# Causal attention: the score mask moves from TensorE matmuls into VectorE's row maxima, and ScalarE empties the value sums

**Profiler page.** How to read it: one execution, slowest core, us unless ns; L and a number is a source line. 1 busy time by engine, 2 the same in 40 slices (tenths; PEclk the granted TensorE clock), 3 DMA queues, 4 the chain that set the end, 5 groups by cost and what they waited for, 6 DMA issues and landing times. The chain is left out here.

```text
span 2756.2 us, 38461 instructions
## 1 busy us (share of the span) xinstructions
PE 2451.9 (89%) x14146; PEld 1559.5 (57%) x14146; DVE 1474.8 (54%) x3735; ACT 948.8 (34%) x1630; POOL 873.2 (32%) x909
## 2 busy tenths in 40 slices
PE   6898989659999995669999999999997758999998
PEld 3444444436666763336666666666654645666675
DVE  5999999722222225446777666776662452222221
ACT  4565566401101010205555455554444550110100
POOL 2566767721111111224233342333311261111111
PEclk9999999769999998869999999999999658999999
DMA  9000100123233224185666656666540742322321
GB/s 272 16 32 35 36 32 32 48 102 134 94 108 119 95 95 140 63 130 93 122 111 109 116 105 119 109 111 106 102 77 25 274 156 72 126 96 99 121 93 51
DMA packets 224167, 274.24 MB, mean 99 GB/s; under 512 B 20679, under 2 KB 203717, under 8 KB 224018
## 3 DMA queue, kind: packets, MB, share of 16 engines
q1 hardware_dynamic: 206790, 236.21, 35.9%
q0 software_dynamic: 12592, 33.26, 3.3%
q10 hardware_dynamic: 4636, 2.79, 0.4%
HBM read 180.04 MB, written 92.67 MB: 99 GB/s over the span
## 5 line engine op out<-in xcount | busy, mean ns | idle before, releaser
L1959 DVE TENSOR_REDUCE b_mneg<-b_p_s 128x1 f32<-128x512 f32 (+3 forms) x1024 | 416.3, 481 | 58.9 <-PE b_p_s L2131 58.9
L1833 ACT ACTIVATE b_pt<-b_p_t 128x512 f32<-128x512 f32 (+1 forms) x512 | 340.0, 703 | 255.6 <-PE b_p_t L2143 255.6
L2130 PE MATMUL b_p_s<-b_ks,b_qs 96*128 96x512 bf16 (+3 forms) x1024 | 240.4, 310 | 24.5 <-DMA b_ks<-parts 23.5
L2142 PE MATMUL b_p_t<-b_qs,b_ks 99*128 99x512 bf16 (+3 forms) x1024 | 232.9, 302 | 7.9 <-ACT b_pt L1833 7.1
L1017 PE MATMUL m_p_h<-m_xeT,m_w 128*128 128x512 f32 x512 | 224.3, 596 | 4.9 <-DMA m_w<-in_L_ffn_w 4.9
L1026 PE MATMUL m_p_y<-m_w,m_hT 128*128 128x256 f32 x1024 | 225.0, 380 | 1.6 <-issue 1.0
L1468 PE MATMUL n_p_y<-n_w,n_hT 128*128 128x256 f32 x1024 | 225.0, 380 | 1.5 <-issue 0.8
L1459 PE MATMUL n_p_h<-n_xeT,n_w 128*128 128x512 f32 x512 | 224.6, 597 | 0.9 <-DVE n_xeT L1353 0.9
L1026 PEld LDWEIGHTS m_p_y<-m_w,m_hT 128*128 128x128 f32 x1024 | 193.2, 190 | 31.0 <-issue 5.4
L1468 PEld LDWEIGHTS n_p_y<-n_w,n_hT 128*128 128x128 f32 x1024 | 193.2, 190 | 30.9 <-issue 5.2
L1178 POOL DMA_INDIRECT out_x<-n_ye,n_dest x64 | 63.0, 985 | 409.8 <-DVE n_ye L1368 403.1
(11 more groups left out here) (389 smaller groups left out, 4451.0 us busy)
## 6 DMA issues: line engine op xcount, KB each, us to landing
m_w<-in_L_ffn_w SPq DMA_DIRECT2D x32, 1024.0 KB, 8.5
n_w<-in_L_ffn_w SPq DMA_DIRECT2D x32, 1024.0 KB, 8.4
parts<-b_qp SPq DMA_DIRECT2D x16, 1536.0 KB, 6.0
b_qs<-parts SPq DMA_DIRECT2D x192, 128.0 KB, 4.7
b_ks<-parts SPq DMA_DIRECT2D x192, 128.0 KB, 7.3
rows<-a_zero SPq DMA_DIRECT2D x16, 520.0 KB, 11.6
m_xe<-rows SPq DMA_DIRECT2D x16, 520.0 KB
n_xe<-rows SPq DMA_DIRECT2D x16, 520.0 KB, 3.6
```

The costliest lines, as they stand in the source:

```text
L1833: nc.scalar.activation(pt[:, g, lo:hi], p_t[:, :, :].rearrange("p a n -> p (a n)")[:, lo:hi], ACT.Exp).then_inc(exp_ev, 1)
L1959: red = lambda i, src: V.tensor_reduce(to(i), src, AX.X, ALU.max, negate=True)
L2130: mm(p_s[:, m, lo:hi], query(i), keys(i), start=True, stop=False, skip_group_check=True)
L2142: mm(p_t[:, bank, lo:lo + SEQ - j * P], key(j), queries(j), start=True, stop=False, skip_group_check=True)
```

**Timings so far.**

| | before |
|---|---|
| time, median of 3 runs | 2759.06 us (2758.54 to 2761.58) |
| the profiled execution, its time and its span | 2757.93 us, 2756.2 us |
| TensorE busy, over the span | 2451.9 us (89%) |
| VectorE busy | 1474.8 us (54%) |
| ScalarE busy | 948.8 us (34%) |
| from 1400 to 1500 us, inside the causal attention: TensorE, VectorE, ScalarE busy | 98.67, 68.25, 50.25 us |
| granted TensorE clock there, as a share of full speed | 1.00 |

**Reference program.**

```python
scores = jnp.einsum('bhqd,bhkd->bhqk', Q, K) / scale
causal = jnp.triu(jnp.ones((l, l), bool), 1)
scores = jnp.where(causal[None, None], -1000000000.0, scores)
scores = scores * head_gates[:, :, None, None]
attn = jax.nn.softmax(scores, axis=-1)
out = jnp.einsum('bhqk,bhkd->bhqd', attn, V)
```

**Patch.** The mask becomes a row of 512 float32 columns, zero but for the triangle in its last 128, and VectorE adds its last n columns to a block of n scores in the same instruction that reduces the block: the sum, times -1, is reduced by the minimum. That instruction also writes its elementwise result, to a scratch tile `junk` in bfloat16. TensorE's four mask matmuls for the scores of a head go; those for the weights stay. The copy of the value sums goes from VectorE to ScalarE, behind the exponentials of the first head of the next group (behind all of them for the last group).

```diff
-        mask_s = sb("mask_s", [P, P], BF16)
+        mask_s = sb("mask_s", [P, SEQ])
+        junk = sb("junk", [P, 2, WIDTH], BF16)
...
-            aff(mask_s[:, :], ALU.is_ge, MASKED, 0, -1, 1).then_inc(const, 1)
+            aff(mask_s[:, SEQ - P:], ALU.is_ge, MASKED, 0, -1, 1).then_inc(const, 1)
...
+                def sums_out(j):
+                    act.wait_ge(pv_ps, HG * (k - 2) + j + 2)
+                    nc.scalar.copy(flat(oT[:, bass.ds(j, 1), :]), p_p[:, 0, :]).then_inc(ot_ok, 1)
...
+                            if g == 0 and j:
+                                sums_out(j - 1)
+                    sums_out(HG - 1)
...
-                def sums_out(j):
-                    dve.wait_ge(pv_ps, HG * (k - 2) + j + 2)
-                    V.tensor_copy(flat(oT[:, bass.ds(j, 1), :]), p_p[:, 0, :]).then_inc(ot_ok, 1)
-
-                if s or t:
-                    for j in range(HG - 1):
-                        if s:
-                            for g in range(GH):
-                                maxima(k, par, GH * j + g)
-                        if t:
-                            sums_out(j)
                 if s:
-                    for g in range(GH):
-                        maxima(k, par, GH * (HG - 1) + g)
-                if s:
+                    for h in range(HEADS):
+                        maxima(k, par, h)
...
-                if t:
-                    sums_out(HG - 1)
             def maxima(k, par, h):
...
-                red = lambda i, src: V.tensor_reduce(to(i), src, AX.X, ALU.max, negate=True)
+                spot = {3: 0, 2: 512, 0: 896, 1: 1024}
+
+                def red(i, src):
+                    n = (i + 1) * P
+                    return V.tensor_tensor_reduce(junk[:, h % 2, spot[i]:spot[i] + n], src, mask_s[:, SEQ - n:], -1.0, -MASKED, ALU.add, ALU.min, to(i))
+
+                wait(dve, smax, first)
                 dve.wait_ge(s_ps, first + 1)
...
-                        mm(p_s[:, m, lo:hi], query(i), keys(i), start=True, stop=False, skip_group_check=True)
-                        last = mm(p_s[:, m, hi - P:hi], ident_b[:, :], mask_s[:, :], start=False, stop=True, skip_group_check=True)
+                        last = mm(p_s[:, m, lo:hi], query(i), keys(i), start=True, stop=True, skip_group_check=True)
```

**After the run.** Change in run time: +0.31%.

| | before | after |
|---|---|---|
| time, median of 7 runs each | 2761.95 us (2758.54 to 2764.13) | 2770.68 us (2763.41 to 2776.83) |
| ratio, 95% interval | | 1.0031 (1.0018 to 1.0043) |
| the profiled execution, its time and its span | 2757.93 us, 2756.2 us | 2770.68 us, 2769.0 us |
| TensorE, VectorE, ScalarE busy from 1400 to 1500 us | 98.67, 68.25, 50.25 us | 98.10, 65.06, 52.12 us |

The account below looks back on a forecast made before the run. The prediction took VectorE and ScalarE's freeing of banks, not TensorE alone, to bound the heads. Accumulator reads (58 us) and ScalarE's copy (14 us) bounded the loss; +44 us was taken, giving 2803 us, range 2758 to 2828.

Parts of the forecast that it names:

- the sign: Whole kernel: slower, at chance 0.78, against faster 0.14 and within 0.2% 0.08.
- a sum of 14 to 58 us of loss: Whole kernel: +14 us from ScalarE's copy if the accumulator reads hide, up to +58 us; +44 us taken.
- TensorE's relief counted as almost nothing: Second attention: four mask matmuls fewer save 0.24 us a head, some 61 us if TensorE alone set the pace; almost none counted.
- The reads of the accumulator, 0.32 us a head: VectorE's reductions, second attention: four reads of 0.08 us a head; three heads delay value sums about 0.9 us a group, 58 us.
- the term that carried the forecast: VectorE's accumulator reads ahead of the value sums: about 0.9 us a group, over 64 groups 58 us.
- that lower end: Whole kernel: about +14 us, from ScalarE's copy, if the accumulator reads hide.
- ScalarE's copy, 0.3 us in three groups of four: ScalarE, between exponentials: a copy of about 0.55 us in a 0.29 us gap, about 14 us in all if reads hide.
- behind a slower VectorE it hides itself: ScalarE's added copy, second attention: hidden if VectorE is slower, instead of costing about 14 us.
- VectorE's freed copy of 0.69 us: VectorE, second attention: the removed copy lay in 1.41 us of idle time, so removing it frees nothing.

Follow-up runs that it names:

- run 25: Not a label but part of "run 25 times more": the kernel before, unchanged, run 25 times more beside the experiments; median 2763.52 us.

**Why the forecast had the sign and not the size.**

The forecast was 2803 us, 44 us above the kernel before, taken from a sum of 14 to 58 us of loss; measured were 8.7 us. The main cause of the loss is that TensorE's saving is worth almost nothing, since TensorE waits for two readers to free its banks, while the change made both readers a little slower: VectorE reduces a head in 1.65 us from start to start instead of 1.61 us, and ScalarE has a copy more. Three numbers show it, of a step (one pass of the loop over sequences): without the mask matmuls alone it took 57.17 us (57.27 before), with VectorE adding the mask as well 57.64 us, with the whole change 57.68 us.

**TensorE's relief counted as almost nothing: right.** The forecast said that the heads are held by VectorE and by the refill of the weight banks behind ScalarE, at about 1.6 us each, and not by TensorE. The four matmuls taken out alone changed the time by a factor of 0.9998 (0.9988 to 1.0007). With both readers cut to half their columns, the last heads of a group followed each other at 1.33 us and a step fell to 52.72 us; cutting VectorE alone left 57.47 us, cutting ScalarE alone 57.13 us. So the time that TensorE saved turned into waits: from 1250 to 2000 us 27.9 us became 83.6 us for VectorE, and 20.3 us became 41.5 us for ScalarE.

The two holds were not equal, which the forecast left open. Without the mask matmuls and without a copy on ScalarE, a group of four heads took 9.03 us with plain reductions and 9.03 us with adding reductions of half the columns, so the weight banks alone set it; it took 9.11 us once VectorE added the mask over whole blocks. So it is the adding of the mask that made VectorE the later of the two.

**The reads of the accumulator, 0.32 us a head: the step that failed.** The forecast found an accumulating operation of 0.41 us with a read of 0.08 us behind it, and added the read to VectorE's time for every block, 0.9 us in a group of four heads. The two traces show that the read is not added: it starts 0.61 us after a reduction of 512 columns, and the next reduction starts with it. A head went from 1.61 to 1.65 us, by 0.04 us and not by 0.32 us. No run tells whether the read, the second operand or the written result takes these 0.04 us. TensorE meets three heads of that before the value sums, 0.12 us, and a group shows 0.08 us of it (9.03 us with the relief alone, 9.11 us with the adding maxima as well); that the rest vanishes because the weight banks were the later hold before is an inference from these numbers. The maxima also end later, so that TensorE waits longer for them at the start of the next step: 4.4 us instead of 2.6 us over 13 steps, 0.14 us each. Four groups of 0.08 us and those 0.14 us make 0.46 us, and the two steps differ by 57.64 - 57.17 = 0.47 us.

That the kernel became slower, as forecast, is therefore in part luck: the term that carried the forecast was about ten times too large (0.9 us a group against 0.08 us). With the reads at nothing the same sum left 14 us, for the copy on ScalarE, and that lower end was the nearer one.

The trace of the kernel before held the answer, in a row that the forecast left out. Timeline of VectorE, first attention:

```profile
503.72 0.22 DVE L549 SCALAR_TENSOR_TENSOR a_e<-a_p_s,a_e 128x64 f32<-128x64 f32 x1
503.87 0.08 DVE L549 DVE_READ_ACCUMULATOR a_e<-a_p_s,a_e 128x1 f32 x1
503.87 0.55 DVE L540 SCALAR_TENSOR_TENSOR a_e<-a_p_s,a_e 128x384 f32<-128x384 f32 x1
...
516.82 0.69 DVE L562 TENSOR_TENSOR a_pay<-a_p_o,a_pay 128x512 f32<-128x512 f32 x1
```

Here, too, read and next operation start at the same 503.87. The row that was used, an operation at 516.39 with its read at 516.73, had a successor that started at 516.82, just as the read ended, which is consistent with a paid read and does not show one.

The Trainium skill, "VectorE: DVE Perf Modes", section "Two Vector instructions with no wait between them", says that an operation that writes out its accumulator is two instructions, and the trace agrees. The same page, section "The DRAIN you can't avoid", says that the next operation does not start until the pipe is empty, and for operations that are not held refers to the section just named; here the next one starts 0.61 us into one of 0.68 us, as the page has it for operations that are not held.

**ScalarE's copy, 0.3 us in three groups of four: mis-sized.** The forecast set 0.55 us of copy against a gap of 0.29 us and carried the rest to the end of the group. Moved alone, the copy delayed the second head by 0.13 us, and by the last head 0.06 us were left; a step grew by 0.23 us, not by 0.9 us, and a group with a copy took 9.13 us, one without 9.06 us. Between two starts on ScalarE the copy took 0.47 us rather than its length of 0.59 us, and the next pair then ran on without its usual pause. A group with a copy takes 9.13 us with plain, with adding and with halved reductions alike, so the copy and the adding reductions run side by side and do not add up: beside the slower reductions the copy added 0.04 us a step, and the forecast's "behind a slower VectorE it hides itself" held nearly. VectorE's freed copy of 0.69 us bought nothing, as forecast: it had lain in idle time.

**What stays open.** 15 steps of 0.41 us are 6.2 us of the 8.7 us between the medians. The rest is no more than the spread of single runs (2763.41 to 2776.83 us after): the kernel before, run 25 times more beside the experiments, has a median of 2763.52 us, 1.6 us above that of its seven runs. The two traces are also apart by 1.2 us in the step that has reductions alone (67.16 us before, 68.35 us after) and by 2.0 us in the step behind it (54.99 and 56.99 us). Of these 3.2 us, two kernels with plain reductions show 1.9 us (the mask matmuls out: 67.48 and 56.56 us) and 2.3 us (the copy moved: 67.53 and 56.88 us) as well, so most of them do not come from the adding reductions; what they come from stays open.

**What to carry to other kernels.**

Count an engine's operations from start to start, not by adding their lengths: an extra instruction in the trace, like the accumulator's read, may lie wholly inside time that was paid already, and a row where its successor had nothing else to wait for settles that. Taking work from the busiest engine pays only if the engines that empty its buffers have room: here TensorE was 98.67% busy, two readers stood within 0.1 us of each other as the pace of a head, and 0.24 us of saved matmuls a head were worth 0.10 us for 16 heads. Moving work onto a reader that stands so close to the hold made it the hold, for 0.04 us a head. Where two engines wait side by side, their delays do not add up: the later one counts.

**What was not expected of the hardware.**

Adding a second tensor from SBUF and writing a result to it beside the accumulator costs VectorE little against a plain reduction from PSUM: 0.68 to 0.69 us for 512 columns, with the next start 0.61 us later, against 0.69 us for the plain one, and 0.04 us over the four blocks of a head. The read, 0.08 us, starts with the next reduction.

The first group of the first full step ran differently in the two profiled executions. Before, the granted clock was 1.00 from 1244 to 1254.5 us, the 2.4 GHz level, and the value sums took 2.36 us; after, it was 0.86 from 1249.5 to 1261.7 us and they took 3.92 us. In the step of reductions alone ahead of it, TensorE had been busy 25.54 of 28.5 us before and 22.68 of 28.4 us after, at granted clocks of 0.56 and 0.50. The kernel with only the copy moved, whose TensorE work is that of before, also took 56.88 us for that first full step (54.99 before, 56.99 after), and the one without the mask matmuls and with halved reductions took 55.23 us. So the slower first group does not follow the missing matmuls, and its cause stays open.
